# A second weight chunk loaded later, and the Toeplitz rows of two heads read as one run

## What was changed

The load of the second weight chunk, `load_w(0, 1)`, moves from ahead of the Toeplitz loads to behind the third of them. The two stores of the kernel rows are issued by SyncE instead of ScalarE, and stand ahead of the wait for the first of them. A Toeplitz block is read as one run of 1,152 numbers for each partition (640 + 512, so with the 128 zeros between the two heads) instead of two runs of 512; the buffers grow accordingly, and `k_sb` lies 2 KB further on. The second half of the last matrix `we`, and the third and fourth quarter of the input, change their places between the Toeplitz loads. VectorE's splits of the first two weight chunks are spread over the first four pairs. The copy of the second half of the rows has a semaphore of its own.

```diff
-        toep = sb("toep", [P, 4, 2, L], F32, r_t)
-        k_sb = sb("k_sb", [NA, H, NB], F32, r_x + 2048)
+        toep = sb("toep", [P, 4, KROW + L], F32, r_t)
+        k_sb = sb("k_sb", [NA, H, NB], F32, r_x + 4096)
...
             load_w(0, 0)
-            load_w(0, 1)
             sp.dma_start(we_a[:, :, :, :], we[E - 1][:, 0:C // 2]).then_inc(we_a_in, 16)
+            def store_k(i):
+                heads = slice(i * H // 2, (i + 1) * H // 2)
+                sp.wait_ge(k_ready, i + 1)
+                sp.dma_start(k_dram[heads, P:KROW].rearrange("h (a b) -> a h b", a=NA), k_sb[:, heads, :]).then_inc(k_out[i], 16)
+            store_k(0)
+            store_k(1)
             sp.wait_ge(zero_out, 16)
             sp.wait_ge(k_out[0], 16)
...
-                sp.dma_start(toep[:, pair % 4, :, :],
-                             bass.AP(k_dram, pair * 2 * KROW + 1, [[1, P], [KROW, 2], [1, L]])).then_inc(toep_in[pair % 4], 16)
+                sp.dma_start(toep[:, pair % 4, :], bass.AP(k_dram, pair * 2 * KROW + 1, [[1, P], [1, KROW + L]])).then_inc(toep_in[pair % 4], 16)
...
-            for pair in range(4):
-                load_toep(pair)
+            load_toep(0)
+            load_toep(1)
+            load_toep(2)
+            load_w(0, 1)
+            load_toep(3)
             load_u(1)
             for pair in range(4, PAIRS):
-                if pair == 6:
-                    sp.wait_ge(aw_done, 5)
-                    sp.dma_start(we_sb[0][:, C // 2:C, :, :], we[E - 1][:, C // 2:C]).then_inc(we_in[E - 1], 16)
                 if pair == PAIRS // 2:
                     sp.wait_ge(k_out[1], 16)
                 load_toep(pair)
-                if pair in (7, 10):
-                    load_u((pair + 2) // 4)
+                if pair == 7:
+                    sp.wait_ge(aw_done, 5)
+                    sp.dma_start(we_sb[0][:, C // 2:C, :, :], we[E - 1][:, C // 2:C]).then_inc(we_in[E - 1], 16)
+                if pair in (5, 9):
+                    load_u(pair // 4 + 1)
...
-            for part in (PART_A, PART_C, PART_B, PART_D):
-                dve_split_w(dve, 0, 0, part)
+            dve_split_w(dve, 0, 0, PART_A)
             for pair in range(PAIRS):
...
-                elif s:
-                    for part in ((PART_A,), (PART_C,), (PART_B, PART_D))[s - 1]:
-                        dve_split_w(dve, 0, 1, part)
+                for f, part in (((0, PART_C), (0, PART_B)), ((0, PART_D), (1, PART_A)), ((1, PART_C), (1, PART_B)), ((1, PART_D),), ())[min(pair, 4)]:
+                    dve_split_w(dve, 0, f, part)
...
-                        last = pe.matmul(cols[:, :, i * BD:C * BD], toep[:, s, k, i * P:(i + 1) * P],
+                        last = pe.matmul(cols[:, :, i * BD:C * BD], toep[:, s, k * KROW + i * P:k * KROW + (i + 1) * P],
```

More of the change, by code:

```diff
@@ L229, in build @@
         zeros_done = sem("zeros_done")
-        rows_in, k_copied = sem("rows_in"), sem("k_copied")
+        rows_in, k_copied, k_copied_late = sem("rows_in"), sem("k_copied"), sem("k_copied_late")
         we_part = [sem(f"we_part{i}") for i in range(C)]
@@ L1101, in _ @@
             dve.tensor_tensor(k_sb[0:1, 0:H // 2, 0], k_sb[0:1, 0:H // 2, 0], dk_sb[:, 0:H // 2], ALU.add).then_inc(k_ready, 1)
-            dve.wait_ge(k_copied, 2)
+            dve.wait_ge(k_copied_late, 1)
             dve.tensor_tensor(k_sb[0:1, H // 2:H, 0], k_sb[0:1, H // 2:H, 0], dk_sb[:, H // 2:H], ALU.add).then_inc(k_ready, 1)
-            for part in (PART_A, PART_C, PART_B, PART_D):
-                dve_split_w(dve, 0, 0, part)
+            dve_split_w(dve, 0, 0, PART_A)
             for pair in range(PAIRS):
@@ L1311, in _ @@
                 copy_aw(act, e)
[L1313 to L1318, removed]
             act.wait_ge(k_done, 2)
-            act.activation(k_sb[:, H // 2:H, :].rearrange("a h b -> a (h b)"), k_ps[1][0:NA, :], ACT.Copy).then_inc(k_copied, 1)
-            store_k(1)
+            act.activation(k_sb[:, H // 2:H, :].rearrange("a h b -> a (h b)"), k_ps[1][0:NA, :], ACT.Copy).then_inc(k_copied_late, 1)
             for e in range(5, E - 1):
```

## The computation

```python
def _L0_cond_ref(u, length, log_dt, C, log_A_real, A_imag, D):
    mask = (jnp.arange(Lq) < length[:, None]).astype(u.dtype)
    u_m = u * mask[:, None, :]
    kernel = _get_kernel(log_dt, C, log_A_real, A_imag, Lq)      # (32, 512)
    y = irfft(rfft(u_m, n=2 * Lq) * rfft(kernel, n=2 * Lq))[..., :Lq]
    return (y + u_m * D[:, None]) * mask[:, None, :]

x = x + _L0_ffn_ref(_L0_cond_ref(x, ...), W_gate, W_up, W_down)  # silu(gate) * up, then down
x = x + _L1_ffn_ref(_L1_cond_ref(x, weight, ids), route_w, A, Bw)  # per-sequence matrix, top-1 low-rank
```

## The kernel as it stood

| | before |
|---|---|
| time, median of 3 (us) | 445.26 (445.13 to 445.33) |
| the profiled execution: its own time, its span (us) | 446.05, 444.4 |
| TensorE busy in the span | 434.4 us, 98% |
| VectorE, ScalarE, GpSimd busy | 300.1, 192.1, 145.0 us |
| TensorE's granted clock over the span | 0.998 |
| moved by the DMA queues | 98.18 MB in 36,952 packets |

### One profiled run, no edit

The page is one execution under the profiler, slowest core; times in us unless marked ns, Lnnn a source line. Parts: engine busy times, 40 slices in busy tenths (PEclk is TensorE's granted clock), DMA queues, the critical chain, the costliest instruction groups (busy, mean ns, idle before and its releaser), DMA issues.

```text
span 444.4 us, 7600 instructions
## 1 busy us (share of the span) xinstructions
PE 434.4 (98%) x2640; PEld 367.1 (83%) x2640; DVE 300.1 (68%) x545; ACT 192.1 (43%) x365; POOL 145.0 (33%) x194
## 2 busy tenths in 40 slices
PE   8998999999999999999999999999999999999995
PEld 8998999888888888787887888888888888788884
DVE  7934766678888876676642766685676669885645
ACT  4723222665665654443421344454454444333200
POOL 0114322298466450130030675552224001323101
PEclk9999999999999999999999999999999999999999
DMA  8998996455646544896686576461125077999613
GB/s 248 419 383 273 369 353 214 164 209 178 214 149 230 202 153 165 322 379 212 189 266 221 201 254 212 158 193 49 47 74 167 3 252 216 346 316 383 258 49 143
DMA packets 36952, 98.18 MB, mean 221 GB/s; under 512 B 4500, under 2 KB 9396, under 8 KB 35508
## 3 DMA queue, kind: packets, MB, share of 16 engines
q1 hardware_dynamic: 30932, 78.71, 50.4%
q0 software_dynamic: 5440, 18.94, 12.2%
q10 hardware_dynamic: 544, 0.07, 0.1%
HBM read 79.93 MB, written 17.78 MB: 220 GB/s over the span
## 4 chain that ended last, share of the span: by engine, by line
PE 84%; DMA 10%; DVE 2%; issue 2%; SPq 1%; ACT 1%; POOL 0%; POOLq 0%; ACTq 0%
PE bk L1541 15%; PE bk L1543 15%; PE bk L1542 15%; PE bk L1830 9%; PE bk L1634 4%; PE bk L1636 3%; PE bk L1635 3%; PE bk L1462 3%; PE bk L1722 3%; PE bk L1798 3%; PE bk L1724 3%; PE bk L1723 3%; DMA we_sb<-we 2%; DMA mb<-aw_dram 2%; DMA dw<-ws_dram 2%
## 5 line engine op out<-in xcount | busy, mean ns | idle before, releaser
L1541 PE MATMUL bk<-y_hi,w_hi 128*128 128x512 f32 x308 | 120.8, 392 | 0.4 <-ACT both_sb L1219 0.4
L1543 PE MATMUL bk<-y_hi,w_lo 128*128 128x512 f32 x308 | 119.9, 389 | 0.0
L1542 PE MATMUL bk<-y_lo,w_hi 128*128 128x512 f32 x308 | 119.9, 389 | 0.0
L1541 PEld LDWEIGHTS bk<-y_hi,w_hi 128*128 128x128 f32 x308 | 57.8, 188 | 13.8 <-issue 2.2
L1543 PEld LDWEIGHTS bk<-y_hi,w_lo 128*128 128x128 f32 x308 | 57.8, 188 | 12.2
L1542 PEld LDWEIGHTS bk<-y_lo,w_hi 128*128 128x128 f32 x308 | 57.8, 188 | 11.8
L766 DVE TENSOR_TENSOR w_lo<-stage,w_hi 128x512 fp32r<-128x512 f32 (+1 forms) x44 | 29.2, 663 | 41.5 <-ACT w_hi L1159 41.3
L1364 POOL TENSOR_TENSOR sums<-stage 128x256 f32<-128x256 f32 x22 | 17.6, 798 | 81.7 <-DMA stage<-wgu 70.2
L1396 POOL DMA_DIRECT2D mb<-aw_dram x40 | 21.6, 541 | 62.3 <-PE bk L1462 31.2
L1830 PE MATMUL bk<-uy,toep 128*128 x256 | 38.8, 314 | 1.3 <-DMA toep<-k_dram 1.3
L1830 PEld LDWEIGHTS bk<-uy,toep 128*128 128x128 f32 x256 | 37.0, 191 | 3.2 <-issue 1.5
(11 more groups left out here) (155 smaller groups left out, 748.8 us busy)
## 6 DMA issues: line engine op xcount, KB each, us to landing
stage<-wgu SPq DMA_DIRECT2D x22, 512.0 KB, 3.3
ds<-ds_dram SPq DMA_DIRECT2D x22, 512.0 KB, 5.1
mb<-aw_dram POOLq DMA_DIRECT2D x40, 272.0 KB, 4.1
toep<-k_dram SPq DMA_DIRECT2D x16, 512.0 KB, 5.3
mby<-aw_dram POOLq DMA_DIRECT2D x24, 272.0 KB, 5.9
ds_dram<-wd_pair SPq DMA_DIRECT2D x11, 512.0 KB, 2.9
dw<-ws_dram SPq DMA_DIRECT2D x21, 256.0 KB, 7.2
we_sb<-we SPq DMA_DIRECT2D x5, 1024.0 KB, 10.9
```

The lines of the kernel that those rows point to most:

```text
L1541: pe.matmul(bank[:, :], w_hi[:, f % 2, w, rows], y_hi[:, y, c, :], start=(start and c == 0), stop=False, skip_group_check=True)
L1542: pe.matmul(bank[:, :], w_hi[:, f % 2, w, rows], y_lo[:, y, c, :], start=False, stop=False, skip_group_check=True)
L1543: last = pe.matmul(bank[:, :], w_lo[:, f % 2, w, rows], y_hi[:, y, c, :], start=False, stop=(c == 1), skip_group_check=True)
```

## A guess before measuring

The convolution was taken as bound by TensorE, with at most 1.3 us to be had ahead of it: 445.26 - 1.1 (earlier start) + 0.3 (stall) = 444.5 us, range 443.8 to 445.9 us.

## Measured

Change in run time: +0.5%.

The change makes the kernel slower: 447.33 us against 444.77 us (medians of 20 executions each), a ratio of 1.005 with a 95% interval of 1.0034 to 1.0065, that is +2.2 us (1.5 to 2.9); the difference of the two medians, 2.6 us, lies within that interval. The profiled execution of the changed kernel took 447.01 us with a span of 445.3 us. That of the kernel before (446.05 us) lies 1.3 us above its median, so the two spans differ by only 0.9 us, and the stages have to be compared one by one.

A forecast was written before the change was run, and what follows sets the result against it.

The forecast's parts named there:

- the start: Ahead of the convolution: with the second weight chunk moved away, the first Toeplitz load comes earlier, a gain of 1.1 us.
- the slack of the fifth pair's load: Load of the fifth pair: 2.0 us of slack against 2.1 us of added traffic, leaving a stall of 0.1 us.
- the third quarter of the input: Two pairs earlier in the load queue, it may make the convolution's stall 0.3 us instead of 0.1 us.
- The rival that was named: Longer runs move at 234 to 285 GB/s; loads of pairs five to seven late; 446.2 us; slower side's chance 0.22.
- VectorE and ScalarE: Moving VectorE's splits and ScalarE's issues touches nothing that ends last; no term in the sum.

## Review

### Why the prediction was wrong

The prediction was 444.5 us, 0.8 us less than the 445.26 us it started from; measured were 447.33 us, a loss of 2.2 us.

**The main cause.** The convolution's loads are bound by the queue they come through, which was already full, and the change puts 1.51 MB more ahead of the Toeplitz block (the convolution's numbers for one pair of heads) of the seventh pair: 0.52 MB of weight chunk, 0.46 MB of zeros read along in seven blocks, and 0.52 MB because a quarter of the input now stands there in place of half a matrix. From the first block's issue to the seventh's landing it takes 21.1 us instead of 17.5, and only 0.9 us of that was to spare (before, the block landed at 52.1 us for products at 53.3). TensorE idles for most of the rest, 1.36 us ahead of the fifth pair and 0.86 us ahead of the seventh, where the convolution before ran in one piece. The seventh block decides: its products begin 0.23 us behind its landing, and its load waits neither for the fifth pair's products nor for their stall, so a shorter stall ahead of the fifth pair leaves a longer one here: in the run that dropped the wait for the second quarter of the input they were 0.29 and 1.40 us. Parts of the change undone take back most of the loss: with the old order of input loads the kernel took only 0.4 us more than before (interval -0.6 to +1.2) and the later stall was gone; with two runs of 512 per block it took 0.5 us more (-0.1 to +1.2) and the seventh block landed after 20.0 us; with both undone, 0.2 us more (-0.4 to +0.8).

**Right: the start.** The prediction had 1.1 us from a shorter way to the first load, with the weight chunk out of it. The store of the rows landed after 5.61 us instead of 6.58, and the idle time ahead of the convolution fell from 1.30 to 0.53 us. The mechanism held; the term was 0.3 us too large, 0.2 us of it because the first block, now 576 KB, took 4.04 us instead of 3.84. (The convolution began 1.17 us earlier, but 0.4 us of that is an earlier issue of the store, 27.55 us instead of 27.95; over the runs it lies between 27.3 and 28.1 us.)

**The step that failed: the slack of the fifth pair's load.** The prediction took 7.3 us from the buffer's release to its use, less 5.3 us, the median of 16 loads, as a slack of 2.0 us that would swallow all but 0.1 us of 2.1 us of added traffic; measured was a stall of 1.36 us, and 1.39 us with the old order of input loads. But the fifth load is not the median one. It comes behind four blocks and a quarter of the input, and the DMA view of the kernel before, from 40 to 41.5 us, has this load alone:

```profile
toep<-k_dram SPq DMA_DIRECT2D x1, 512.0 KB, 6.8
```

Issued at 41.34 us it landed at 48.18, and the fifth pair began at 38.70 + 4 x 2.43 = 48.42 us: with 0.24 us from landing to the first product there was no slack at all. The convolution before ran without a stall because its queue was just on time. In all eight profiled executions the fifth pair begins 0.24 us behind the landing of its block, so an earlier start of the first pair is worth only as much as that block comes earlier. It began at 48.4 us before and at 48.72 after; with the chunk behind the blocks but the old order and two runs restored, at 48.32, after a stall of 1.26 us that ate the whole early start. The bytes ahead are not all that moves it: with the same loads ahead, the block landed 1.1 us earlier in the two executions in which a fetch of 16 KB of instructions came at 47 us or later and not at 42 to 44 us. Whether the fetch is the reason, no run shows.

**The second step: the third quarter of the input.** Put ahead of the seventh pair's load it was priced at 0.2 us. It is 1.05 MB, 2.5 us at the 0.42 MB per us of this queue, of which the half matrix that left this place gives back 1.25 us; with the old order the seventh block landed 1.7 us sooner after the first one's issue. The quarter also carries a wait, which holds up SyncE for 4.2 us and lets the queue run nearly dry for one slice (117 GB/s). With that wait taken away the block came only 0.45 us earlier and the stall ahead of it was 1.40 us, so in the profiled executions the bytes are the larger part. By the times the division stays open: that run took 1.0 us more than before (+0.3 to +1.7), against 2.2 with the wait.

**The rival that was named came near, by another way.** The prediction's way to the slower side had the blocks of pairs five to seven late, and 446.2 us, because long runs (now 1,152 numbers in one piece per partition, before two runs of 512) might move slowly. The fifth and the seventh did come late. But the slices with the first blocks moved 220 to 300 GB/s with long runs and 234 to 285 GB/s with short ones, and from 45 to 47 us, with the queue full, it moved 414 GB/s with long runs against 393 with short ones (422 and 388 in the kernels with the old order). So long runs are not slow; they make up for part of the zeros, and a block that is 12.5% larger takes some 7% longer (0.590 MB at 414 GB/s against 0.524 MB at 393). The kernel that read 1,024 contiguous numbers per partition is not explained by that: with 6.29 MB its seventh block took 22.2 us where two runs took 20.0, and its times lay between 444.75 and 449.40 us.

**Right: VectorE and ScalarE.** Moving splits and issues between them moved no end: with the order and the runs undone and the moved splits left in, the kernel took 0.2 us more than before, which its interval (-0.4 to +0.8) can't part from nothing.

The Trainium skill, "DMA: Bandwidth & Descriptors", section "Queues, rings and completion order", says that each of the DMA engines consumes the descriptors of a ring in order; this case's trace agrees, with a block issued 2.75 us earlier behind the same bytes and landing 0.45 us earlier. The same page of the Trainium skill, section "Issuing engines are not separate DMA queues", says that transfers issued from different engines end up on the same DMA engines; the trace agrees, with the store of the rows taking 6.58 us from ScalarE's queue and 6.72 us from SyncE's behind the same loads.

### What to carry to other kernels

Price a load that is put ahead of others by the margin of the very transfer that waits behind it, issue plus its own time to landing against its use, and not by the median of its line: a consumer without a stall may be a queue that is just on time. Where the queue is full, an earlier start of the consumer is worth nothing beyond the first buffers, and a gap between two rows that is read along to make one run of two costs more than the longer run gives back (here 12.5% more bytes for 5% more GB/s). A load taken out of one critical chain should not be put at the head of the next one.

### What the runs showed of the hardware

A stall can cost more than itself. In the profiled execution of the run with 1,024 contiguous numbers, TensorE idled 2.40 us ahead of the seventh pair. Busy time by stretch in that run (the stretch, its length, then PE, PEld, DVE, ACT, POOL, then the granted clock, DMA share, GB/s):

```profile
52.00:55.00 3.00, 0.60 (x6) 0.47 (x5) 1.42 (x4) 0.00 (x0) 0.00 (x0) 0.96 0.96 365
55.00:57.00 2.00, 2.00 (x6) 1.82 (x7) 0.00 (x0) 0.00 (x0) 0.00 (x0) 0.50 1.03 420
57.00:59.00 2.00, 2.00 (x13) 1.88 (x11) 0.00 (x0) 0.00 (x0) 0.00 (x0) 0.70 1.03 422
59.00:61.00 2.00, 2.00 (x15) 1.90 (x14) 1.75 (x5) 0.00 (x0) 0.00 (x0) 1.00 0.90 356
```

After the idle stretch the granted clock is 0.50, the lower of its two levels (1.2 GHz), and back at 1.00 by 59 us; the last ten pairs took 25.84 us instead of the 24.48 us that they took in the changed kernel, 1.36 us more on top of the stall. The changed kernel's own stalls of 1.36 and 0.86 us left the clock at 1.00 in its profiled execution. But of its 20 executions the three with the lowest mean clock (0.990 to 0.994) took 448.3 to 451.0 us and the eight at 1.000 took 445.3 to 447.8 us; whether stalls of the same kind lowered it there, no trace shows. The median of those eight is 446.8 us, still 2.0 us above the kernel before, so the clock is not the main part of the loss.
